# The normalisation of each of eight stages: square root with the epsilon as bias, mean and reciprocal applied in one pass per block of 64 columns, turned block by block

## The edit

The square root of ScalarE reads the variance directly and gets epsilon as its bias, from a small tile that VectorE fills once at the start. VectorE no longer adds epsilon, nor subtracts the mean ahead of the root. After the reciprocal it makes eight instructions, one for each 64-channel block, that subtract the mean and multiply by the reciprocal, both given as one value per partition; each raises a semaphore. TensorE waits for each block apart, and computes eight dummy products where it computed twelve.

```diff
-NORM_FILL = 12
+NORM_FILL = 8
+NORM_EPS = (1e-6, 1e-5)
...
+        self.eps = sb("eps", [P, 2])
...
-def norm_vector(v, m, eps):
+def norm_vector(v, m):
 
     k = m.norms + 1
-    do = lambda ins: m.dve_step(v, ins)
-    var, dev, rdev = (m.stat[:, j, :] for j in range(1, 4))
-    full = [P, NB, C]
+    rdev = m.stat[:, 3, :]
     for j in range(NB):
         m.dve_step.go_on(v.bn_stats(m.moments[:, j, 0:6], m.X[:, j, :]))
     v.wait_ge(m.dve_step.sem, m.dve_step.n)
     for j in range(NB):
-        m.dve_step.go_on(v.bn_aggr(m.moments[:, j, 6:8], m.moments[:, j, 0:6]))
-    v.wait_ge(m.dve_step.sem, m.dve_step.n)
-    v.tensor_scalar(var.unsqueeze(2), m.moments[:, :, 7:8], eps, None, ALU.add).then_inc(m.sem("norm_var"), 1)
-    do(v.tensor_tensor(m.Xn[:], m.X[:], m.moments[:, :, 6:7].broadcast_to(full), ALU.subtract))
+        v.bn_aggr(m.moments[:, j, 6:8], m.moments[:, j, 0:6]).then_inc(m.sem("norm_var"), 1)
+    v.wait_ge(m.sem("norm_var"), NB * k)
     v.wait_ge(m.sem("norm_dev"), k)
-    do(v.reciprocal(rdev, dev))
-    v.tensor_tensor(m.Xn[:], m.Xn[:], over(rdev, full), ALU.mult).then_inc(m.sem("norm_out"), 1)
-    v.wait_ge(m.sem("norm_out"), k)
+    m.dve_step(v, v.reciprocal(rdev, m.stat[:, 2, :]))
+    for j in range(NB):
+        v.tensor_scalar(m.Xn[:, j, :], m.X[:, j, :], m.moments[:, j, 6:7], rdev[:, j:j + 1], ALU.subtract, ALU.mult).then_inc(m.sem("norm_out"), 1)
+    v.wait_ge(m.sem("norm_out"), NB * k)
+
+
+def norm_dev(a, m):
+
+    a.wait_ge(m.sem("norm_var"), NB * (m.norms + 1))
+    a.activation(m.stat[:, 2, :].unsqueeze(2), m.moments[:, :, 7:8], ACT.Sqrt, bias=m.eps[:, m.norms % 2:m.norms % 2 + 1]).then_inc(m.sem("norm_dev"), 1)
...
 def turn_tensor(t, m):
 
     keep_warm(t, m, 2, NORM_FILL)
-    t.wait_ge(m.sem("norm_out"), m.norms + 1)
     for j in range(NB):
+        t.wait_ge(m.sem("norm_out"), NB * m.norms + j + 1)
         last = t.transpose(m.PS[0:C, j // 4, (j % 4) * P:(j % 4 + 1) * P], m.Xn[:, j, :], m.ident[:])
         if j % 4 == 3:
             last.then_inc(m.sem("norm_turned"), 1)
...
         @block.vector
         def _(v):
+            for j in range(2):
+                m.dve_step.go_on(v.memset(m.eps[:, j:j + 1], NORM_EPS[j]))
             v.wait_ge(m.sem("x_turned"), 1)
```

More of the change, by code:

```diff
@@ L103, in norm_vector @@
     for j in range(NB):
-        m.dve_step.go_on(v.bn_aggr(m.moments[:, j, 6:8], m.moments[:, j, 0:6]))
-    v.wait_ge(m.dve_step.sem, m.dve_step.n)
-    v.tensor_scalar(var.unsqueeze(2), m.moments[:, :, 7:8], eps, None, ALU.add).then_inc(m.sem("norm_var"), 1)
-    do(v.tensor_tensor(m.Xn[:], m.X[:], m.moments[:, :, 6:7].broadcast_to(full), ALU.subtract))
+        v.bn_aggr(m.moments[:, j, 6:8], m.moments[:, j, 0:6]).then_inc(m.sem("norm_var"), 1)
+    v.wait_ge(m.sem("norm_var"), NB * k)
     v.wait_ge(m.sem("norm_dev"), k)
-    do(v.reciprocal(rdev, dev))
-    v.tensor_tensor(m.Xn[:], m.Xn[:], over(rdev, full), ALU.mult).then_inc(m.sem("norm_out"), 1)
-    v.wait_ge(m.sem("norm_out"), k)
+    m.dve_step(v, v.reciprocal(rdev, m.stat[:, 2, :]))
[5 more added lines that the diff above has]
+    a.activation(m.stat[:, 2, :].unsqueeze(2), m.moments[:, :, 7:8], ACT.Sqrt, bias=m.eps[:, m.norms % 2:m.norms % 2 + 1]).then_inc(m.sem("norm_dev"), 1)
 def norm_scalar(a, m):
     k = m.norms + 1
-    a.wait_ge(m.sem("norm_var"), k)
-    a.activation(m.stat[:, 2, :], m.stat[:, 1, :], ACT.Sqrt).then_inc(m.sem("norm_dev"), 1)
+    norm_dev(a, m)
     for h in range(2):
@@ L158, in images_tensor @@
     keep_warm(t, m, 2, NORM_FILL)
-    t.wait_ge(m.sem("norm_out"), k)
     for j in range(NB):
+        t.wait_ge(m.sem("norm_out"), NB * (k - 1) + j + 1)
         last = t.transpose(m.PS[0:C, j // 4, (j % 4) * P:(j % 4 + 1) * P], m.Xn[:, j, :], m.ident[:])
@@ L463, in _ @@
             do(v.memset(edge[:, :, C:C + 1], 1.0))
-            norm_vector(v, m, 1e-6)
+            norm_vector(v, m)
             step = m.dve_step
@@ L877, in _ @@
             v.tensor_tensor(fold[:], m.ident[:, 0:C], m.ident[:, C:2 * C], ALU.add).then_inc(S("fold"), 1)
-            norm_vector(v, m, 1e-5)
+            norm_vector(v, m)
             v.wait_ge(S("const"), N_CONST)
```

## What the kernel has to compute

```python
def _layernorm(x, axis=-1, eps=1e-05):
    m = jnp.mean(x, axis=axis, keepdims=True)
    v = jnp.var(x, axis=axis, keepdims=True)
    return (x - m) / jnp.sqrt(v + eps)
```

## Where the time went without the edit

| quantity | value |
|---|---|
| median of 3 runs | 603.95 us (602.52 to 607.27) |
| profiled execution | 604.76 us, span of the profile 602.7 us |
| mean granted TensorE clock | 0.885 of full speed |
| PE busy | 488.2 us (81%) |
| DVE busy | 405.4 us (67%) |
| ACT busy | 240.3 us (40%) |
| POOL busy | 158.6 us (26%) |

### One profiled run, no edit

How to read it: one execution, slowest core, us unless ns; L and a number is a source line. 1 busy time by engine, 2 the same in 40 slices (tenths; PEclk the granted TensorE clock), 3 DMA queues, 4 the chain that set the end, 5 groups by cost and what they waited for, 6 DMA issues and landing times. The chain is left out here.

```text
span 602.7 us, 9560 instructions
## 1 busy us (share of the span) xinstructions
PE 488.2 (81%) x3410; PEld 321.7 (53%) x3410; DVE 405.4 (67%) x1192; ACT 240.3 (40%) x370; POOL 158.6 (26%) x150
## 2 busy tenths in 40 slices
PE   5748788999988799697899788769987879969921
PEld 4638776777867685566443444454354443324410
DVE  2594467754544664679893588489458878969966
ACT  2210348652322841281443788246712425420011
POOL 2000100987883000301000599043001050520000
PEclk9555889999996999789999877879998999979875
DMA  3820003444102500500300000040002010000000
GB/s 75 187 59 0 1 2 101 139 114 128 50 1 69 79 0 0 176 23 6 105 0 1 1 1 2 0 108 1 0 1 82 2 49 1 2 2 0 1 1 17
DMA packets 21680, 23.88 MB, mean 40 GB/s; under 512 B 11348, under 2 KB 16451, under 8 KB 21248
## 3 DMA queue, kind: packets, MB, share of 16 engines
q1 hardware_dynamic: 21632, 23.26, 15.0%
HBM read 19.74 MB, written 0.26 MB: 33 GB/s over the span
## 5 line engine op out<-in xcount | busy, mean ns | idle before, releaser
L668 POOL TENSOR_SCALAR l0f_back<-l0w_iota,l0f_token 128x1024 fp32r<-128x1024 f16 x23 | 65.8, 2878 | 39.5 <-DVE l0f_token L974 31.9
L206 PE MATMUL PS<-ident 128*128 128x128 f32 x420 | 59.2, 306 | 10.9 <-PEq L1254 2.5
L206 PEld LDWEIGHTS PS<-ident 128*128 128x128 f32 x420 | 56.7, 220 | 13.6 <-issue 13.2
L1511 POOL TENSOR_TENSOR l2c_den<-l2c_far,l2c_den 128x1024 f32<-128x1024 f32 x16 | 37.3, 2368 | 51.0 <-ACT l2c_den L1670 51.0
L995 DVE TENSOR_TENSOR l0f_hid<-l0f_silu,PS 114x512 f32<-114x512 f32 (+1 forms) x36 | 23.9, 663 | 33.5 <-ACT l0f_silu L846 33.5
L2585 DVE SCALAR_TENSOR_TENSOR l3g_ring<-l3g_rows,l3g_ad,l_countT 128x1024 f32<-128x1024 f32 (+1 forms) x36 | 39.2, 1169 | 6.5 <-PE PS L2798 5.7
L1520 PE MATMUL PS<-l2c_xp,l2c_wqkv 128*128 128x512 f32 x72 | 31.8, 593 | 1.3 <-ACT l2c_xp L128 1.3
L846 ACT ACTIVATE l0f_silu<-PS 114x512 f32<-114x512 f32 (+1 forms) x36 | 20.8, 578 | 24.4 <-PE PS L743 23.9
L1098 PE MATMUL PS<-l1c_vrow,l1c_pos_w 112*128 112x256 f32 x112 | 25.4, 386 | 1.4 <-issue 1.4
L743 PE MATMUL PS<-l0f_xs,l0f_wr 64*114 64x128 f32 (+1 forms) x360 | 25.6, 278 | 0.0
L743 PEld LDWEIGHTS PS<-l0f_xs,l0f_wr 64*114 64x114 f32 (+1 forms) x360 | 22.0, 174 | 4.7 <-issue 4.7
(11 more groups left out here) (650 smaller groups left out, 1090.2 us busy)
## 6 DMA issues: line engine op xcount, KB each, us to landing
l0f_wr<-in_l_w SPq DMA_DIRECT2D x30, 170.5 KB
l0w_w<-in_l_w SPq DMA_DIRECT2D x16, 170.5 KB, 4.9
l0f_w2r<-l0w_w SPq DMA_DIRECT2D x15, 171.0 KB
l3k_edge<-in_edges SPq DMA_DIRECT2D x2, 1024.0 KB, 6.2
l2c_wqkv<-in_l_wqkv SPq DMA_DIRECT2D x3, 384.0 KB, 4.2
l0w_w<-in_l_w SPq DMA_DIRECT2D x8, 142.5 KB
l2f_raw<-in_l_w SPq DMA_DIRECT2D x2, 512.0 KB, 6.5
l1c_pos_w<-in_l_pos_w SPq DMA_DIRECT2D x1, 784.0 KB, 4.9
```

What stands on the lines that cost most here:

```text
L206: t.matmul(m.PS[:, bank, 0:P], m.ident[:], m.ident[:], start=True, stop=True)
L668: g.tensor_scalar(back[:, n % 4, :], ew.iota[:], token[:, c, k, at:at + 1], None, ALU.is_equal).then_inc(S("back"), 1)
L1511: g_.tensor_tensor(den[:, u % R], heads(far, u), den[:, u % R], ALU.subtract).then_inc(S("exponent"), 1)
```

## Forecast, written ahead of the run

The prediction took the norm's chain, opening each of eight sequential stages, to lie on the path wherever nothing else ends later. 603.95 - 4 gain + 2 contention = about 602.0 us, range 598.0 to 606.0.

## On the chip

New time over old: 1.0035, so close to no change.

| | before | after |
|---|---|---|
| median | 604.4 us (19 runs) | 606.75 us (19 runs) |
| lowest to highest | 602.52 to 607.27 | 601.53 to 611.65 |
| span of the profile | 602.7 us | 605.9 us |
| DVE busy | 405.4 us | 409.5 us |
| dummy products L206 / L208 | 420 rows | 356 rows |

The ratio is 1.0035 with a 95% interval of 1.0019 to 1.0051: slower by about a third of a per cent. The forecast was 602.0 us, in a range of 598.0 to 606.0.

What follows compares the result with a forecast made beforehand.

Steps and rivals of the forecast that it cites:

- 4 us of gain from five stages: Eight norms give 6.4 us at most; layer-1 convolution, layer-3 convolution and layer-1 feed-forward give almost nothing, leaving five stages, 4 us.
- 2 us for contention: Graph attention and first stage: per-block VectorE instructions may wait beside GpSimd's fills, as epsilon did (0.76 against 0.17); 2 us lost.
- The prediction's way to a slow result: All eight blocks queue behind GpSimd's fills in two stages, 9.6 us against 4 gained, about 609.5; slower by over 1%: 0.06.
- the gain of 0.8 us per quiet stage: Quiet norm: epsilon removed about 0.2, turning overlapped 0.9, blocks about 1.0 instead of 0.69 costing 0.3; net 0.8 us.
- this stage waits for weights, as the prediction said: Layer-1 convolution: products wait for GpSimd's weight split, so the shorter norm gives almost nothing there.
- Fewer dummies should not matter: Before each norm's turns: eight dummies for twelve cost nothing, since TensorE waited 0.69 us after twelve in a quiet stage.

## Afterwards

### Why the prediction was wrong

The kernel was forecast at 602.0 us, about 2 us faster than the 603.95 then measured, and it took 606.75 against 604.4, slower by 0.35%. The forecast took 4 us of gain from five stages and gave back 2 us for contention. Both terms were mis-sized: the gain was about nothing, and the contention cost some 3.5 us in one stage.

*The main cause of the slowdown is the graph-attention stage*, where the per-block instructions wait behind GpSimd's fills of stage-local tiles. The eight took 3.54 us there and 1.87 in a quiet stage. The first products started 7.10 us after the first statistics in place of 5.81, and then ran at half clock (granted clock 0.50 for 6.7 us); at a fixed instruction some 20 us into the stage 3.55 us were lost. Two different edits that take this wait away bring that instruction back from 24.01 us after the first statistics to 19.92, with GpSimd's fills held until the norm was done, and to 20.73, with the whole-tile passes put back in that stage alone; before, it was at 20.46. The second also put the pass into another form. In the time of the whole kernel the effect is near the noise: the ratios to before were 0.9997 (0.9963 to 1.0031) and 0.9996 (0.9962 to 1.0030), against 1.0035 (1.0019 to 1.0051) for the change. The intervals overlap, so the wait and its cost in the stage are shown, and the size of about 2 us for the kernel is rough.

The prediction had named this contention and took back 2 us for two stages. That is too little by the half-clock products, which it did not count: 1.29 us were lost in the norm and 2.26 behind it. In the first stage, the other of the two, the contention cost next to nothing: the blocks took 2.20 us, and the first product came 5.71 us after the first statistics in place of 5.67. The prediction's way to a slow result, that all eight blocks queue at some 0.7 us each in both stages, had the right cause; the blocks lost 3.54 - 1.87 = 1.67 us and 0.33 us.

The Trainium skill, "SBUF — State Buffer", section "SBUF: two separate sides", has a VectorE instruction in a two-port mode and a GpSimd instruction exclude each other, and an instruction with two SBUF inputs only against a GpSimd instruction that reads SBUF. The trace agrees in its times: blocks of up to 1,768 ns beside memory fills, and the two-input multiply at 0.69 us beside the same fills. That the blocks run in a two-port mode, no run here shows.

*The step that failed first is the gain of 0.8 us per quiet stage.* It put the eight blocks at 1.0 us, from statistics of the same columns that took 1.11 for eight. They took 1.87. In the feed-forward stage of layer 2 the reciprocal started 0.40 us earlier, because the subtract pass was out of its way, which the prediction did not count. Turning ended 0.36 us after the last block in place of 1.12 after the whole pass. But the blocks took 1.18 us more than the one pass they replaced, so the last block was turned 4.70 us after the first statistics in place of 4.67, and the next products started at 5.37 in place of 5.39. Dropping the epsilon instruction did not help here by itself: with whole passes and epsilon in the root the tile was ready at 3.55 us after the first statistics, as before, and the root itself went from 0.21 to 0.31 us. The Trainium skill, "ScalarE: Activation LUTs", section "What ACT_TABLE_LOAD costs", puts a per-partition operand such as this bias at about 93 ns; the trace has 0.10 us.

In the five stages that the forecast counted on, from the first to the last of the kernel, the first product behind the norm came 0.04 us later, 0.47 earlier, 0.89 earlier, 0.02 earlier and 1.29 later in the two traces. That adds up to 0.05 us, where the forecast had 4. The 0.89 are in the layer-2 convolution, where the epsilon instruction had itself waited 0.93 us for the end of a GpSimd fill:

```profile
285.59 1.80 POOL L1506 MEMSET l2c_vt<- 128x2048 f32 x1
...
286.49 0.93 DVE L106 TENSOR_SCALAR stat<-moments 128x8 f32<-128x8 f32 x1
```

The runs agree with a gain near nothing: with the whole-tile passes put back in the graph-attention stage alone, the rest of the change stands in the other seven, and the ratio was 0.9996, that is 0.2 us of gain with 2 us of doubt either way.

*Where dummies ended late* the change started products earlier. In the layer-1 convolution TensorE began at half clock, twelve dummies ended after the tile was ready, and turning waited for them; with eight, the next products start 2.1 us earlier. But this stage waits for weights, as the prediction said, and was only 0.65 us shorter in the two traces. The 1.0 us in the layer-1 feed-forward is no steady gain: two kernels with the same code in that stage started its products 0.2 and 0.1 us earlier than before.

*"Fewer dummies should not matter" fails when nothing else is changed.* The prediction took it from one quiet stage, where TensorE waited 0.69 us behind twelve. In the kernel before, eight dummies alone gave 607.31 us, ratio 1.0069 (1.0033 to 1.0106), and a mean granted clock of 0.870 in place of 0.894; in some stages TensorE turns at half clock, 1.92 us for eight blocks in place of 1.04. With whole passes in all stages and epsilon in the root the ratio was 1.0039 (1.0008 to 1.0070). With the per-block pass in seven stages, and whole passes in the graph-attention stage, it was 0.9996, and twelve dummies instead of eight made that 0.9988. By these means the per-block pass mainly repays what the fewer dummies cost. The intervals overlap from step to step, so this is likely and not shown, and why the clock stays low with eight is open.

Left open: half-clock stretches 57 us and later in the graph-attention stage added about 3.5 us in the trace after. They also showed without any wait in the norm, in the trace with the fills held, and did not show in the trace with the wait and twelve dummies. No run here ties them to the change.

### What to carry to other kernels

Before a whole-tile pass on VectorE is cut into blocks so that the next engine can start early, price one small instruction in the trace: eight of 64 columns with two per-partition operands took 1.87 us where two whole passes took 0.69 each, and the pipeline then runs at that pace. Ask also what the chain waited for before: here the reciprocal had waited for the subtract pass and not for the root, so taking epsilon out gained nothing by itself in a quiet stage. Look at what GpSimd does in the same stretch, because a VectorE form that waits for its fills can cost more than the change gains; moving the fills behind the norm took the wait away with one semaphore wait (315 ns for the longest block in place of 1,768). And measure the removal of dummy products alone: here it cost 0.69% in the kernel before and nothing that could be seen in the changed one.

### What the runs showed of the hardware

- One per-block instruction of 64 columns was held for 1,768 ns behind several GpSimd fills in a row, not one; with the fills held back the longest took 315 ns.
- The wait went by form here: the two-input multiply of 512 columns took 0.69 us beside the same fills.
- VectorE ran eight instructions of 64 columns with two per-partition operands in 1.87 us, one every 0.22 us, and eight statistics of the same columns in 1.11.
- TensorE granted clock: in the two traces whose turns were fed late in the graph-attention stage it stood at 0.50 (1.2 GHz) for some 6.7 us behind the first products; in the one with the fills held it stood at 1.00 (2.4 GHz) there.
- Eight dummy products in place of twelve before each of the eight norms took the mean granted clock of the runs from 0.894 to 0.870 in the kernel before; in the changed kernel it was 0.876 with eight and 0.888 with twelve, and there the time did not differ beyond the noise.
